# TensorE's program of a paired recurrence: a loop of six pairs per turn against 32 pairs written out

## The edit

TensorE's loop over pairs 1 to 30 is replaced by a loop of the building program, so that its instructions stand in the program 30 times, one pair after the other, and every semaphore count is a constant. The instructions themselves, their order and what they wait for stay as they were; no other engine's program is changed.

```diff
-    TURNS = 6
...
                 products(0, -1, 0, 1, True, False)
                 pieces(0, 0, 0, True, False, True)
                 products(1, 0, 1, 0, True, True)
-                with pe.Fori(0, (NP - 2) // TURNS) as j:
-                    for u in range(TURNS):
-                        p, s = TURNS * j + 1 + u, (1 + u) % 2
-                        pieces(p, s, TURNS // 2 * j + (1 + u) // 2, True, True, True)
-                        products(p + 1, p, 1 - s, s, True, True)
+                for p in range(1, NP - 1):
+                    pieces(p, p % 2, p // 2, True, True, True)
+                    products(p + 1, p, 1 - p % 2, p % 2, True, True)
                 pieces(NP - 1, 1, (NP - 2) // 2, True, True, False)
                 products(NP, NP - 1, 0, 1, False, True)
                 pieces(NP, 0, NP // 2, False, True, False)
```

## The program it belongs to

```python
q = (x @ Wq); k = (x @ Wk); v = (x @ Wv)          # each to (b, s, H, HD)
g = sigmoid(x @ Wf + bf)

def step(state, inp):
    qt, kt, vt, gt = inp
    state = state * gt[..., None] + vt[..., None] * kt[..., None, :]
    out_t = einsum('bhij,bhj->bhi', state, qt)
    return (state, out_t)

out = scan(step, 0, over the 128 steps)
out = layernorm(out) * gamma + beta
x = layernorm(x + (out * silu(x @ Wg)) @ Wout)
# then: x = layernorm(x + cross_attention(x, ctx)); x = layernorm(x + ffn_quantized(x))
```

## Baseline

| what | value |
|---|---|
| median of 3 runs | 2107.28 us (2105.57 to 2107.8) |
| the profiled execution | 2109.26 us, span 2107.3 us |
| TensorE matmul (PE) busy | 1955.1 us, 93% |
| TensorE weight load (PEld) busy | 1332.4 us, 63% |
| VectorE (DVE) busy | 1559.2 us, 74% |
| ScalarE (ACT) busy | 1236.8 us, 59% |
| GpSimd (POOL) busy | 314.9 us, 15% |
| mean granted TensorE clock | 0.98 of full speed |
| instruction DMA queue q8 | 160 packets, 2.62 MB |
| the recurrence | about the first 755 us of the span |

### Its profile

One profiled execution on the slowest core, in us unless ns is written; L12 is line 12 of the kernel. 1 busy time (PEld: TensorE's weight loads), 2 busy tenths in 40 slices (PEclk: granted clock), 3 DMA queues, 4 the chain that ended last, 5 costly groups with the idle time before them and its releaser, 6 DMA issues. The chain is left out here.

```text
span 2107.3 us, 72273 instructions
## 1 busy us (share of the span) xinstructions
PE 1955.1 (93%) x29175; PEld 1332.4 (63%) x29175; DVE 1559.2 (74%) x2809; ACT 1236.8 (59%) x2015; POOL 314.9 (15%) x324
## 2 busy tenths in 40 slices
PE   7999999999999879999999999999879988799798
PEld 4666666666666657777777777777634433244687
DVE  6777777777777757767776777677546599998897
ACT  4454444454444436676667667766545666588565
POOL 1111211210100111111111111111100123200022
PEclk9999999999999989999999999999989999999999
DMA  3010010010010011010011001100069788689574
GB/s 121 23 33 24 23 34 23 23 31 26 23 31 26 16 54 32 31 45 30 30 30 45 30 30 39 36 30 30 2 180 276 256 314 312 226 352 425 188 263 157
DMA packets 121319, 205.19 MB, mean 97 GB/s; under 512 B 44851, under 2 KB 98358, under 8 KB 121142
## 3 DMA queue, kind: packets, MB, share of 16 engines
q1 hardware_dynamic: 121142, 202.43, 28.2%
HBM read 108.01 MB, written 85.98 MB: 92 GB/s over the span
## 5 line engine op out<-in xcount | busy, mean ns | idle before, releaser
L1348 PE MATMUL ff_twin<-ff_xq,w_uh 128*128 (+1 forms) x1152 | 347.0, 383 | 39.5 <-DVE ff_top L1717 25.2
L1348 PEld LDWEIGHTS ff_twin<-ff_xq,w_uh 128*128 128x128 f16 x1152 | 110.8, 98 | 189.0 <-issue 44.0
L1348 PE MATMUL ff_twin<-ff_xq,w_ul 128*128 (+1 forms) x576 | 220.1, 382 | 0.0
L545 ACT ACTIVATE x<-rec_e,rec_hidden 128x512 f32<-128x512 f32 x256 | 155.8, 702 | 36.6 <-PE rec_e L380 36.6
L1126 DVE TENSOR_REDUCE mneg<-att_s 128x4 f32<-128x512 f32 x256 | 159.0, 683 | 18.2 <-PE att_s L902 17.2
L661 DVE TENSOR_TENSOR x<-rec_x,rec_until 128x512 f32<-128x512 f32 x256 | 158.8, 682 | 17.5 <-PE rec_x L364 17.5
L392 PE MATMUL rec_x<-x 32*32 32x64 f32 x8192 | 147.2, 219 | 16.4 <-DVE x L661 11.3
L392 PEld LDWEIGHTS rec_x<-x 32*32 32x32 f32 x8192 | 125.9, 107 | 53.4 <-issue 53.0
L1030 ACT ACTIVATE att_e<-att_s 128x512 f32<-128x512 f32 x256 | 132.2, 604 | 36.5 <-PE att_s L922 36.5
L349 PE MATMUL rec_f<-rec_xT,w_rec 128*128 128x256 f32 x512 | 137.9, 403 | 0.9 <-ACT rec_v L527 0.9
L341 PE MATMUL rec_f<-w_rec,rec_xT 128*128 128x512 f32 x256 | 128.5, 625 | 6.2 <-DVEq L594 5.0
(11 more groups left out here) (245 smaller groups left out, 4359.2 us busy)
## 6 DMA issues: line engine op xcount, KB each, us to landing
raw_scratch<-ff_out SPq DMA_DIRECT2D x32, 768.0 KB, 3.5
ff_in<-raw_scratch SPq DMA_DIRECT2D x32, 768.0 KB, 5.9
gate_scratch<-ff_out SPq DMA_DIRECT2D x28, 768.0 KB, 3.6
ff_in<-gate_scratch SPq DMA_DIRECT2D x28, 768.0 KB, 9.2
product_scratch<-ff_out SPq DMA_DIRECT2D x28, 768.0 KB, 8.8
ff_out<-product_scratch SPq DMA_DIRECT2D x28, 768.0 KB, 5.9
att_x<-in_x SPq DMA_DIRECT2D x32, 256.0 KB, 2.7
att_ctx<-in_ctx SPq DMA_DIRECT2D x32, 256.0 KB, 2.9
```

The lines of the kernel that those rows point to most:

```text
L545: A.activation(out, E[(s + k) % 2][:], ACT.Exp, bias=hidden[:, asks, r:r + 1] if r < NR else 0.0, scale=-1.0 if asks else 1.0).then_inc(q[ ...
L1348: m = T.matmul(bank_.rearrange("p (b n) -> p b n", b=BT), weights(wp, kc, a, c), tile[:, xp, :, kc], start=(i == 0), stop=(i == len(terms) ...
```

## Timing with the edit

Run time stayed within half a per cent, down by 0.36%.

The kernel written out takes 2100.23 us (median of 20 runs, 2097.7 to 2106.68) against 2107.51 us (20 runs of the kernel before): ratio 0.9964, 95% interval 0.9957 to 0.9971, or 7.3 us less. The forecast was 2092 us, 15 us less. The profiled execution took 2100.28 us, its span is 2098.3 us.

The account below looks back on a forecast made before the run. TensorE was taken to set the recurrence's pace: 29 clean pairs of 21.85 us make 633.65 us, against 653.37 taken. Of the 19.7 us lost, 4 to 5 stay and about 15 are saved: 2092 us, 8 in 10 between 2087 and 2099.

Parts of the forecast that it names:

- The turns of the loop: TensorE's loop turning back four times, after every six pairs: on average 1.87 us each for refetching the head, 7.5 us together.
- a lowered clock: TensorE's clock after a turn: granted 0.61 from 307 to 310 us, the group of 64 products taking 1.65 us, not 1.09.
- Register waits: TensorE's waits on counts held in registers in the loop: claimed to show no visible cost.
- I leave 4 to 5 us: Stray gaps in the recurrence away from turns, such as 0.61 us at 110.92, that may stay after writing out: 4 to 5 us.
- The rival named for a slower outcome: Code run once arrives more slowly than a loop's body: 0.7 us in each of 30 pairs, 2113 us; chance of slower 0.04.
- the 15 us: Predicted saving in the recurrence: about 15 of the 19.7 us lost over 29 pairs, reaching the kernel's end.

## Looking back

### Why the prediction was half right

**The turns of the loop were the cost, and taking them away is the gain.** The prediction put the cost into the four places where TensorE's loop of six pairs turned back, with a stall of about 1.9 us at the head and a lowered clock behind most of them. Of the recurrence's 32 pairs, 29 full ones were compared; a clean pair, one without a stall, takes 21.85 us. The four pairs with a turn had taken 13.3 us more than clean ones; written out, the same four take 0.8 us more. Of the 13.3 us, 7.5 stood at the four heads, as forecast. Three turns lost about 1.55 us more behind the head, where the clock was granted at half for 3.4 us: from the products at the head to the next pair's scores one of them took 21.05 us (307.32 to 328.37), a clean pair 19.49 (59.87 to 79.36). The fourth turn kept its clock and lost 1.1 us in two small gaps. With a body of two pairs and 14 turns the kernel took 2135.94 us in place of 2107.5, and its pairs with a turn lost 3.2 us each, as the four had lost 3.3. The head waits although nothing but TensorE's own program is late: in the kernel before, all four long waits, 1.83 to 2.19 us, end 1.75 to 1.88 us after a packet of the instruction queue has landed. The Trainium skill, in "Runtime: NRT & Kernel Launch", section "Instruction fetch mechanics", says that a branch to code outside the blocks at hand forces a fetch before the engine can go on; this trace agrees, with these four waits in its loop and none of them in the kernel written out.

**Register waits cost nothing, as was said.** A clean pair is 21.84 to 21.86 us with register arithmetic and 21.86 to 21.87 us without.

**The step that failed: "I leave 4 to 5 us" for stray gaps.** It was mis-sized. The written-out kernel loses 9.8 us on 29 pairs in its trace. The prediction went by visible gaps, such as one of 0.61 us; the pair-to-pair starts of the kernel before already showed 6.5 us lost in the 25 pairs without a turn, which left at most 13.3 us for the turns, and not 15. And those 25 pairs lose more now, 9.0 us.

What stays is TensorE running out of program in the stretch of small products. The 64 products of 32x32 inside chunks, with their 64 weight loads, follow each other in 1.03 us, four times a pair. The program arrives in packets of 256 instructions: from one stall to the next the written-out kernel runs a whole multiple of 256 of them, in all ten cases. In its densest stretch TensorE runs 256 instructions in 1.7 us, and packets never started closer than 3.2 us in the written-out recurrence. Elsewhere the stream catches up, and 14 of the 29 pairs are within 0.1 us of clean; a pair stalls when a packet happens to end inside the dense stretch. The further evidence: 11 of 11 issue gaps end 1.21 to 1.48 us after a packet's landing; with x loaded for two pairs only and no output stored, and so without any data transfer in these pairs, 12.3 us are still lost; with half of the inside products no gap is left among them. The same page and section of the Trainium skill call the cost of crossing a block mostly hidden; the trace agrees with that, as 11 of some 125 packets were waited for visibly, but what was not hidden is 9.8 us on 29 pairs. A loop meets the packets' ends at the same places in every pass: in the kernel before the third of the five pairs between turns lost 0.9 to 1.2 us in each of the five passes, and with two pairs in the body the pair without a turn never lost anything. The written-out program meets them at a new place in each pair. That this drift explains the rise from 6.5 to 9.0 us fits these places, but was not tried by moving the code.

**The rival named for a slower outcome did not happen.** The prediction gave 0.7 us for each pair if code that runs once arrives more slowly than a loop's. In the kernel before, the pairs of the first pass over the body lost 1.05 us and those of the later passes, which run the same code again, 1.08 to 1.87; written out, the loss is 0.34 us a pair.

**The rest of the 15 us.** The four pairs with a turn gave 12.5 us and the other 25 took 2.6 back. So the trace saved 9.9 us in the 29 pairs, and it gave 0.9 us back ahead of them and behind them. The one execution that the forecast was read from, 2109.26 us, was 1.75 us slower than the median of before, which takes 9.0 us down to 7.3.

### What to carry to other kernels

Where an engine streams hundreds of small instructions in a loop and sets the pace, price a turn of its loop from the trace: what the pair with the turn takes over a clean one, here 3.2 to 3.3 us, times the turns. Then price what stays in the same way, from the starts of one group in every pass and not from the visible gaps, and take that as a floor that writing out does not lift: what lowered it here was fewer instructions in the stretch where the gaps stood (9.8 to 3.4 us with half of the inside products). One execution's span is no median; here 1.75 of the 9.0 us between two spans were that alone.

### What the runs showed of the hardware that was not expected

An instruction stall ends at a nearly fixed time after a packet has landed: 1.1 to 1.6 us in every issue gap of the recurrence's full pairs, in the kernel before and in the written-out one with its data transfers, without them, and with three times their bytes (9.44 MB against 3.15 in 130 us). TensorE's program comes only about one packet ahead: at 113 of the 118 packet ends from the written-out kernel's first gap on, the packet that was needed next had landed and no later one had. With about 1 MB of extra copies per pair the same gaps grew, one of them from 0.46 to 2.15 us, and the 29 pairs lost 26.3 us in place of 9.8.

The stalls at turns pull the clock along: behind three of the four turns of the kernel before it was granted at half for 3.4 us, and it stayed granted in full from 36 to 700 us once the turns were gone. A single long gap can do the same: without data transfers the clock fell behind a gap of 1.01 us, yet it held behind one of the turns, with its stall of 1.93 us. The lowered clock cost about 1.55 us at each of its three turns, not much less than the stall at the head. That the pair of the turn whose clock held was only 0.3 to 0.7 us shorter (24.77 us against 25.07 to 25.45) comes from two more gaps behind its head, and from the stalls' own spread of 1.83 to 2.19 us.
